# A layer norm with attention and a two-layer local-attention FFN stack: new orders in the first pass, in passes 5 to 7 and in the last FFN step

## The diff under test

There are three groups of edits, all of order, waits and places; the arithmetic stays but for how the last norm is written.

- First pass: the transposed attention weights go to two other PSUM banks than the x transposes use; TensorE's wait for the low parts of the weights moves from ahead of the x transposes to the first projection; VectorE normalises batch 1 after the four rotations of batch 0 instead of amid them.
- Passes 5 to 7: GpSimd waits until VectorE has finished the pass's four rotations before it starts on the weights.
- Last step: the mean is taken by two matmuls straight from the residual, the squares and the variance in two halves, the affine part moves from ScalarE to VectorE and is done once; the turned-back tiles have four PSUM banks instead of two, and other places among silus, FFN and `combine`; batch 6's `combine` moves to GpSimd. VectorE's waits for the loads of x and s, which stood one in each `combine`, now stand all eight ahead of the first.

```diff
@@ -287,3 +287,3 @@
     psT, psO = C.psP[:, 0:512], C.psP[:, 512:1024]
-    w_bank = (ring[0], ring[1], psT)
+    w_bank = (psS[0], psS[1], psT)
     qkT_bank = (psT, psP[0])
@@ -370,2 +370,4 @@
                     pool.tensor_tensor(dst[:, :, :, 1], src[:, :, :, 0], tab[:, :, :, 1], ALU.mult).then_inc(S["t2_done"], 1)
+            if isinstance(i, int) and B - 3 <= i < B:
+                pool.wait_ge(S["rot_done"], TT * (i + 1))
             if isinstance(i, int) and i == B - 3:
@@ -584,3 +586,3 @@
                 maxima(i, 3)
-            if has_next(i, front):
+            if has_next(i, front) and back:
                 normal(i + 1)
@@ -601,2 +603,4 @@
                 first_rotation(dve, 1)
+            if has_next(i, front) and not back:
+                normal(i + 1)
         statistics(0)
@@ -625,4 +629,2 @@
             last.then_inc(S["w_tr"], 1)
-        pe.wait_ge(S["id_bf"], 1)
-        pe.wait_ge(S["w_lo"], 3)
 
@@ -639,2 +641,5 @@
             tok = slice((t % TT) * P, (t % TT + 1) * P)
+            if isinstance(i, int) and i == 0 and t in (0, TT):
+                pe.wait_ge(S["id_bf"], 1)
+                pe.wait_ge(S["w_lo"], 3 if t else 2)
             if t < 2:
@@ -802,3 +807,3 @@
              "pT_sb0 pT_sb1 o_ps o_hi o_lo wo_ps x_attn h_sum mean_ps d_done sqF_done sq_sum var_ps lnF_done rstdF_done hn_done affine_done "
-             "f_hi f_lo w1_ps gelu_done u_done u_hi u_lo u_lo_last w2_ps x_ffn y_ps silu_done prod_done sum_done out_done").split()
+             "f_hi f_lo w1_ps gelu_done u_done u_hi u_lo u_lo_last w2_ps x_ffn y_ps silu_done prod_done sum_done prod_side sum_side mean_end sq_end scaled out_done").split()
     S = {n: sem(n) for n in names}
@@ -807,3 +812,3 @@
     xs_in = [sem(f"xs_in{b}") for b in range(B)]
-    y_of = (psP[:, N:2 * N], psS[:, N:2 * N])
+    y_of = (psP[:, N:2 * N], psS[:, N:2 * N], psP[:, 0:N], psS[:, 0:N])
 
@@ -887,2 +892,8 @@
 
+    def last_parts(b, few):
+
+        g = xT[:, b, 0:2 * X1].rearrange("p (k c) -> p k c", k=KD)[:, few, 0:N].rearrange("p k (t d) -> p k t d", t=TT)
+        x, s = (xs[:, j, b].rearrange("p t (k d) -> p k t d", k=KD)[:, few] for j in range(2))
+        return g, x, s
+
     def first_high(act):
@@ -934,3 +945,6 @@
             out = io["out"][b].rearrange("(t p) d -> p t d", p=P)
-            ge(sp, S["sum_done"], b + 1)
+            if b == B - 2:
+                sp.wait_ge(S["sum_side"], 1)
+            else:
+                ge(sp, S["sum_done"], b + 1 - (b == B - 1))
             if b < B - 1:
@@ -939,3 +953,3 @@
                 sp.dma_start(out[:, :, 0:P], xs[:, 0, b, :, 0:P]).then_inc(S["out_done"], 16)
-                ge(sp, S["sum_done"], B + 1)
+                ge(sp, S["sum_done"], B)
                 sp.dma_start(out[:, :, P:], xs[:, 0, b, :, P:]).then_inc(S["out_done"], 16)
@@ -989,2 +1003,9 @@
                 scale(i, 3)
+            if not attn:
+                pool.wait_ge(xs_in[B - 2], 32)
+                ge(pool, S["silu_done"], KD * (B - 1))
+                g, x, s = last_parts(B - 2, slice(0, KD))
+                pool.tensor_tensor(g, g, s, ALU.mult).then_inc(S["prod_side"], 1)
+                pool.wait_ge(S["prod_side"], 1)
+                pool.tensor_tensor(x, g, x, ALU.add).then_inc(S["sum_side"], 1)
             if attn:
@@ -1052,3 +1073,3 @@
             ge(act, S["y_ps"], n + 1)
-            act.activation(xT[:, b, c * X1:c * X1 + N], y_of[n % 2], ACT.Silu).then_inc(S["silu_done"], 1)
+            act.activation(xT[:, b, c * X1:c * X1 + N], y_of[n % 4], ACT.Silu).then_inc(S["silu_done"], 1)
 
@@ -1096,6 +1117,7 @@
                 act.preload_act_table_set(SILU)
-                for n in range(9):
+                for n in range(6):
                     silu(n)
-                square()
-                silu(9)
+                ge(act, S["d_done"], i)
+                for k in range(KD):
+                    act.activation(sqF[:, k, :], dF[:, k], ACT.Square).then_inc(S["sq_end"], 1)
                 act.preload_act_table_set(NLE)
@@ -1103,6 +1125,5 @@
                 act.preload_act_table_set(SILU)
-                high_f()
-                for k in range(KD):
-                    affine(k)
-                for n in range(10, 14):
+                ge(act, S["hn_done"], i)
+                act.activation(fhi[:, :, :], dF, ACT.Copy).then_inc(S["f_hi"], 1)
+                for n in range(6, 10):
                     silu(n)
@@ -1114,3 +1135,3 @@
                 act.preload_act_table_set(SILU)
-                for n in range(14, 2 * B):
+                for n in range(10, 2 * B):
                     silu(n)
@@ -1214,7 +1235,5 @@
 
-            n = b + few.start + 1
+            n = b + few.start + 1 - (b == B - 1)
             ge(dve, S["silu_done"], KD * b + few.stop)
-            ge(dve, xs_in[b], 32)
-            g = xT[:, b, 0:2 * X1].rearrange("p (k c) -> p k c", k=KD)[:, few, 0:N].rearrange("p k (t d) -> p k t d", t=TT)
-            x, s = (xs[:, j, b].rearrange("p t (k d) -> p k t d", k=KD)[:, few] for j in range(2))
+            g, x, s = last_parts(b, few)
             dve.tensor_tensor(g, g, s, ALU.mult).then_inc(S["prod_done"], 1)
@@ -1276,12 +1295,17 @@
                 less_mean()
+                for b in range(B):
+                    dve.wait_ge(xs_in[b], 32)
                 combine(0)
-                sum_squares()
-                combine(1)
-                normalize()
-                ge(dve, S["affine_done"], KD * i)
+                ge(dve, S["rstdF_done"], i)
+                for k in range(KD):
+                    dve.tensor_tensor(dF[:, k], dF[:, k], psF[:, 0:N], ALU.mult).then_inc(S["scaled"], 1)
+                for k in range(KD):
+                    dve.wait_ge(S["scaled"], k + 1)
+                    last = dve.tensor_scalar(dF[:, k], dF[:, k], W.gcol[:, lf, k:k + 1], W.bcol[:, lf, k:k + 1], ALU.mult, ALU.add)
+                last.then_inc(S["hn_done"], 1)
+                ge(dve, S["f_hi"], i)
                 dve.tensor_tensor(flo[:, :, :], dF, fhi[:, :, :].bitcast(F32), ALU.subtract).then_inc(S["f_lo"], 1)
-                combine(2)
-                combine(3)
+                combine(1)
                 gated(i, 0, lf, attn)
-                combine(4)
+                combine(2)
                 for j in range(1, HT):
@@ -1289,7 +1313,7 @@
                     u_low(i, j - 1, attn)
-                    if j == 3:
-                        combine(5)
+                    if j in (2, 3):
+                        combine(j + 1)
                 u_low(i, HT - 1, attn)
                 add_ffn(i, 0, lf)
-                combine(6)
+                combine(5)
                 combine(7, slice(0, 1))
@@ -1471,5 +1495,5 @@
             ge(pe, S["x_ffn"], KD * (B + b) + (c + 1 if b == B - 1 else KD))
-            ge(pe, S["silu_done"], n - 1)
+            ge(pe, S["silu_done"], n - 3)
             for t in range(TT):
-                last = pe.transpose(y_of[n % 2][:, t * P:(t + 1) * P], xT[:, b, c * X1 + t * P:c * X1 + (t + 1) * P], ident[:, :])
+                last = pe.transpose(y_of[n % 4][:, t * P:(t + 1) * P], xT[:, b, c * X1 + t * P:c * X1 + (t + 1) * P], ident[:, :])
             last.then_inc(S["y_ps"], 1)
@@ -1491,9 +1515,15 @@
 
-                for n in range(4):
+                for n in range(2):
                     turned_back(n)
-                mean(i)
-                for n in range(4, 10):
+                for k in range(KD):
+                    ge(pe, S["x_attn"], KD * (i - 1) + k + 1)
+                    last = pe.matmul(psF[:, 0:N], ones[:, :], xT[:, B - 1, k * (X1 - 1):k * (X1 - 1) + N], start=(k == 0), stop=(k == KD - 1))
+                last.then_inc(S["mean_ps"], 1)
+                for n in range(2, 6):
                     turned_back(n)
-                variance(i)
-                for n in range(10, 14):
+                for k in range(KD):
+                    ge(pe, S["sq_end"], k + 1)
+                    last = pe.matmul(psF[:, N:2 * N], ones[:, :], sqF[:, k, :], start=(k == 0), stop=(k == KD - 1))
+                last.then_inc(S["var_ps"], 1)
+                for n in range(6, 10):
                     turned_back(n)
@@ -1501,4 +1531,7 @@
                     hidden(i, j, attn)
-                ge(pe, S["x_attn"], KD * i)
+                    if 2 <= j < 4:
+                        turned_back(2 * j + 6)
+                        turned_back(2 * j + 7)
                 down(i, 0, range(HT))
+                ge(pe, S["silu_done"], 12)
                 down(i, 1, range(0, 3))
```

More of the change, by code:

```diff
@@ L1276, in step @@
                 less_mean()
+                for b in range(B):
+                    dve.wait_ge(xs_in[b], 32)
                 combine(0)
-                sum_squares()
+                ge(dve, S["rstdF_done"], i)
[6 more added lines that the diff above has]
+                ge(dve, S["f_hi"], i)
+                dve.tensor_tensor(flo[:, :, :], dF, fhi[:, :, :].bitcast(F32), ALU.subtract).then_inc(S["f_lo"], 1)
                 combine(1)
```

(7 more changed lines are left out.)

## The computation

```python
# x: (8, 512, 256) f32
def _L0_attn_ref(x, w_q, w_k, w_v):
    q, k, v = (einsum('bmd,ed->bme', x, w) for w in (w_q, w_k, w_v))
    q_rot, k_rot = _rotate(q, cos, sin), _rotate(k, cos, sin)
    scores = einsum('bqd,bkd->bqk', q_rot, k_rot) / sqrt(d)
    attn = softmax(where(causal, scores, -inf))
    return einsum('bqk,bkd->bqd', attn, v)

def _layer(x, wqkv, qs, ksc, wo, lg, lb, w1, b1, w2, b2):   # run for 2 layers
    h = shift_token(x)
    q, k, v = to_heads(split(h @ wqkv, 3))                   # 8 heads of 64
    q, k = rotary_xpos(l2norm(q) * qs, l2norm(k) * ksc)
    o = local_attention(q, k, v)                             # windows of 128, own and previous
    x = x + o @ wo
    h = shift_token(x)
    mu, var = h.mean(-1), h.var(-1)
    h = (h - mu) / sqrt(var + 1e-05) * lg + lb
    a, g = split(h @ w1 + b1, 2)
    return x + (a * gelu(g)) @ w2 + b2

xn = _layernorm(x, axis=-1)
s = _L0_attn_ref(xn, w_q, w_k, w_v)
g = _silu(_L0_ffn_ref(xn, ...))                              # the two layers above
return x + s * g
```

## The kernel as it stood

| what | before |
|---|---|
| time, median of 3 runs | 1428.98 us (1427.89 to 1430.09) |
| time of the profiled execution | 1429.2 us |
| its span in the trace | 1427.3 us |
| TensorE matmul busy | 1374.4 us (96%) |
| VectorE busy | 967.2 us (68%) |
| ScalarE busy | 876.4 us (61%) |
| GpSimd busy | 763.8 us (54%) |
| DMA, mean over the span | 23 GB/s, 33.33 MB |

### One profiled run, no edit

The page is one execution under the profiler, slowest core; times in us unless marked ns, Lnnn a source line. Parts: engine busy times, 40 slices in busy tenths (PEclk is TensorE's granted clock), DMA queues, the critical chain, the costliest instruction groups (busy, mean ns, idle before and its releaser), DMA issues.

```text
span 1427.3 us, 24111 instructions
## 1 busy us (share of the span) xinstructions
PE 1374.4 (96%) x7740; PEld 1050.6 (74%) x7740; DVE 967.2 (68%) x2671; ACT 876.4 (61%) x2223; POOL 763.8 (54%) x522
## 2 busy tenths in 40 slices
PE   6999997999999999999999999999999999999987
PEld 5777775777777777777777767777777777777766
DVE  5878667767666666666666777676767676766657
ACT  3556656475757574747576676656575757574764
POOL 2335767373737382837374746565564747373710
PEclk9999999999999999999999999999999999999998
DMA  7011100000000000000001010000000000000036
GB/s 219 30 59 56 59 30 1 0 1 0 0 0 0 0 0 0 0 0 0 0 1 59 2 60 1 1 0 0 0 0 0 0 0 0 0 0 0 0 128 226
DMA packets 35243, 33.33 MB, mean 23 GB/s; under 512 B 8364, under 2 KB 32896, under 8 KB 35200
## 3 DMA queue, kind: packets, MB, share of 16 engines
q1 hardware_dynamic: 35200, 32.79, 7.2%
HBM read 24.39 MB, written 8.39 MB: 23 GB/s over the span
## 4 chain that ended last, share of the span: by engine, by line
PE 77%; ACT 11%; DVE 5%; issue 4%; POOL 2%; DMA 0%; ACTq 0%; SPq 0%; DVEq 0%; POOLq 0%
PE l_psF L1394 9%; PE l_psP L837 9%; PE l_ring L837 9%; PE l_ring L1394 8%; PE l_ring L1464 7%; ACT l_att L1068 7%; PE l_psP L1448 6%; PE l_psF L1482 6%; PE l_psS L1405 5%; PE l_psS L1417 4%; PE l_ring L648 3%; PE l_psF L1434 2%; PE l_psP L683 1%; PE l_psS L666 1%; ACT L1158 1%
## 5 line engine op out<-in xcount | busy, mean ns | idle before, releaser
L950 POOL TENSOR_TENSOR l_att<-l_att 128x1024 f32<-128x1024 f32 x64 | 153.1, 2403 | 318.0 <-DVE l_att L875 318.0
L1002 POOL TENSOR_TENSOR l_att<-l_att,l_rinv 128x1024 f32<-128x1024 f32 x64 | 126.6, 1978 | 70.3 <-DVE l_rinv L1238 69.7
L1048 ACT ACTIVATE l_att<-l_psP 128x384 f32<-128x384 f32 (+1 forms) x128 | 70.2, 548 | 121.1 <-PE l_psP L1448 120.6
L1243 DVE COPY l_att<-l_psP 128x384 f32<-128x384 f32 (+1 forms) x128 | 78.8, 616 | 86.7 <-PE l_psP L1448 83.6
L1448 PE MATMUL l_psP<-ident,l_att 128*128 128x128 f32 x896 | 124.8, 280 | 2.0 <-DVE l_att L1243 1.5
L1448 PEld LDWEIGHTS l_psP<-ident,l_att 128*128 128x128 f32 x896 | 98.9, 141 | 32.4 <-issue 28.2
L957 POOL TENSOR_TENSOR l_att<-l_att,l_rn 128x1024 f32<-128x1024 f32 x64 | 120.9, 1910 | 0.7 <-ACT l_rn L856 0.5
L1068 ACT ACTIVATE l_att<-l_psF,l_nb 128x256 f32<-128x256 f32 x256 | 117.8, 482 | 2.1 <-DVE l_nb L1231 2.1
L966 POOL TENSOR_TENSOR l_u_lo<-l_att,l_u_hi 128x512 fp32r<-128x512 f32 x75 | 96.0, 1292 | 39.0 <-ACT l_u_hi L1043 38.7
L1464 PE MATMUL l_ring<-l_att 128*64 128x256 f32 (+1 forms) x1024 | 112.3, 362 | 2.0 <-ACT l_att L1048 1.4
L1231 DVE CUSTOM_DVE_ANT_0 l_psF<-l_psF,w_mask 128x256 f32<-128x256 f32 x256 | 101.0, 454 | 16.4 <-issue 16.4
(11 more groups left out here) (209 smaller groups left out, 4039.6 us busy)
## 6 DMA issues: line engine op xcount, KB each, us to landing
a_tables<-in_x SPq DMA_DIRECT2D x8, 512.0 KB, 4.3
scratch_s<-a_o SPq DMA_DIRECT2D x8, 512.0 KB, 3.2
l_att<-in_x SPq DMA_DIRECT2D x8, 512.0 KB, 8.6
l_att<-scratch_s SPq DMA_DIRECT2D x8, 512.0 KB, 8.9
out_dram<-l_att SPq DMA_DIRECT2D x7, 512.0 KB, 7.8
aw_stage<-in_wqkv SPq DMA_DIRECT2D x2, 768.0 KB, 6.1
l_att<-in_wqkv SPq DMA_DIRECT2D x2, 768.0 KB, 5.7
w_w_raw<-in_w SPq DMA_DIRECT2D x2, 640.0 KB
```

What stands on the lines that cost most here:

```text
L950: pool.tensor_tensor(rot[:, t, :], rot[:, t, :], t2[t % 2], ALU.add).then_inc(S["added"], 1)
L1002: pool.tensor_tensor(pr, pr, along(inv, 2 * P), ALU.mult).then_inc(S["p_done"], 1)
```

## Timing with the edit

The edit cost 0.96% of the run time.

| what | before | after |
|---|---|---|
| time, median | 1430.02 us (6 runs) | 1443.18 us (6 runs, 1442.15 to 1445.28) |
| ratio after / before | | 1.0096, 95% interval 1.0083 to 1.0109 |
| profiled execution, its span | 1429.2 us, 1427.3 us | 1442.56 us, 1440.8 us |
| first residual add of the last step | 1377.16 us | 1369.00 us |
| first FFN matmul of the last step | 1395.42 us | 1402.00 us |

The change made the kernel slower by about 13.2 us. By the marks of the two traces, everything ahead of the last step became 8.2 us shorter (1377.16 to 1369.00), and the last step became 21.7 us longer: 71.8 us (1369.00 to 1440.8) instead of 50.1 (1377.16 to 1427.3). Of this, 14.7 us lie between the first residual add and the first FFN matmul (33.0 us instead of 18.3), and 6.9 us behind that matmul (38.8 us instead of 31.9).

A forecast was written before the change was run, and what follows sets the result against it. TensorE was taken to bound nearly the whole kernel. Last step 14.5 us longer (12.8 before the FFN's first matmul, 1.7 more), beginning 4.2 and passes 5 to 7 2.8 shorter: +7.5, so 1436.5 us, range 1430 to 1442.

The forecast's parts named there:

- the landing of its loads: Last step: 8.39 MB of x and s begin near 1377 us, at 327 GB/s landed near 1402.5.
- what lies behind the first FFN matmul: Last step: transposes moved in among the FFN's matmuls and later silus add an estimated 1.7 us.
- The main cause: Last step: VectorE waits for all eight loads before its first combine, so the FFN's first matmul starts 12.8 us later.
- From the end of the wait to the first FFN matmul: Last step: combine (two of 1.23 us), scaling 1.28, affine part 0.9, rounding copy about 1.05; matmul near 1408.2.
- The beginning and passes 5 to 7: Beginning: idle time and batch 1's normalisation leave the chain, 4.2 us off; passes 5 to 7: TensorE's waits shrink, 2.8 off.
- The gain in the norm chain: Last step: the new norm chain would be some 6 us shorter, but stands behind VectorE's wait for the loads.

## Review

### Why the prediction had the direction and the cause right, and the size too small

The kernel was forecast to go from 1429 to 1436.5 us, with a range up to 1442, and took 1443.18 us. The range missed: two terms of the last step, the landing of its loads and what lies behind the first FFN matmul, were too small, the second by far the more.

**The main cause: right.** The forecast was that VectorE, which now waits for all eight loads of x and s ahead of its first combine, would hold up the norm that stands behind that combine in its order. It did: VectorE stood idle for 23.1 us, until the last load had landed, and TensorE for 23.4 us, until the FFN's input was ready. With one wait in each combine, and all else of the change kept, the kernel took 1421.69 us, 21.5 us less than with the eight waits in front. With the eight waits put into the kernel before, and nothing else changed, that kernel went from 1430.01 to 1450.59 us. Both runs say the same: the place of these waits costs some 21 us, by itself more than the whole loss of 13.2 us.

**The landing of the loads: a term mis-sized by 1.7 us.** The forecast had 25.5 us, from 8.34 MB moved in 25.5 us before. The loads took 27.2 us, from the end of the last attention product at 1368.86 to the end of the wait at 1396.05. The forecast took that rate from a window of the kernel before, 1377.0 to 1402.5 us, that ended ahead of the last load and held bytes of stores: there, too, the last load, issued at 1395.34, landed 8.9 us later, at 1404.2, which is 27.2 us after the last attention product. A wait for the last load also holds the thin end, in which 1394 to 1396 us of the changed kernel brought 112 and 12 GB/s; from 1371 to 1392 the rate was 351 GB/s. The Trainium skill, "DMA: Bandwidth & Descriptors", section "Specifications", gives a limit of about 358 GB/s of HBM for a core; these loads stay under it with 351, but the kernel before moved 393 GB/s from 26.4 to 31.5 us and 384 from 1404.3 to 1408.0, so it is no limit for every stretch of these traces. From the end of the wait to the first FFN matmul, 5.7 us were forecast and 5.95 measured (1396.05 to 1402.00). So this matmul came 14.7 us later after the residual add than before, not 12.8.

**Behind the first FFN matmul: the step that failed, +1.7 us forecast, +6.9 measured.** The forecast counted the transposes moved in among the FFN's products and the later silus. It put two things at nothing.
- GpSimd's share. Batch 6's combine was moved to GpSimd, where it meets VectorE's combines in the tail. VectorE's 128x1024 addition then ended at 1430.66 us, 1.1 us after GpSimd's first operation ended at 1429.56, and its 128x512 product at 1433.40, 0.54 us after GpSimd's second at 1432.86: to judge by these ends, each waited for the end of GpSimd's operation and did its work behind it. The last transposes of TensorE waited 4.1 us for the addition behind them instead of 0.8. With GpSimd's two operations cut to two elements for each partition, the wait was 0.8 again and the kernel took 1440.17 us, 3.0 us less. The Trainium skill, "SBUF — State Buffer", sections "Who interferes with whom" and "SBUF: two separate sides", states that a VectorE instruction with two SBUF inputs contends with a GpSimd instruction that reads SBUF, and that whichever starts first holds the shared ports for its whole length; the trace agrees, with 3.30 us for 1.23 and 2.82 for 0.69.
- The clock. TensorE was idle for 23.4 us ahead of the FFN, and the granted clock stood at its lower level (0.50, 1.2 GHz) when it began again. The first of the FFN's six steps took 4.69 us (1402.00 to 1406.69) instead of 3.57 (1395.42 to 1398.99), which is 1.1 us more; the mean granted clock of that step was 0.58 instead of 0.79. The last transposes, behind the wait of 4.1 us, ran at 0.50 instead of 1.00 and took 1.11 us instead of 0.66. No run holds the clock apart from the waits.

The rest is as forecast in kind: two pairs of transposes inside the FFN, 0.8 us each (1412.30 to 1413.09, 1415.97 to 1416.76), and a wait of 0.4 us for a late silu. With 3.3 us of longer wait for the addition and 1.6 us of lower clock, that makes up the 6.9 us.

**The beginning and passes 5 to 7: near in size, in part by luck; 7.0 us forecast, 8.1 measured.** Alone, these edits took the kernel from 1430.01 to 1421.95 us. For the first pass the forecast was that 1.46 us of idle TensorE and the 2.99 us normalisation of batch 1 leave the chain, 4.2 us in all. The transposes of batch 1 start at 29.07 us instead of 33.03, so the pass gives 4.0, but not by these parts. VectorE's first addition of a rotation starts 2.0 us earlier (18.84 instead of 20.87) and its last ends 3.3 us earlier (27.09 instead of 30.44), so the normalisation gave about 1.3 us: of the seven operations from that first addition on, six took 1.2 to 1.3 us with GpSimd's products beside most of them, where before five took 0.7. The last 0.6 us are TensorE's, whose granted clock was 0.50 from 26.4 to 31.5 us before and 1.00 from 22.0 to 29.1 us in the changed kernel. TensorE's waits for rotations in passes 5 to 7 fell from 4.8 to 0.3 us, and by pass 8 the lead was 7.0 us: these passes give about 3.1 (2.8 forecast). The last 1.1 us appear in the first attention step of the second part, where the granted clock of TensorE was 0.76 in 249 to 256 us before, and 1.00 in the same 7 us of the changed kernel (242 to 249). That this clock belongs to the change is not shown: in the changed kernel with GpSimd's two operations cut to two elements for each partition it was 0.76 there again, and in the kernel before with only the eight waits moved it was 1.00.

**The gain in the norm chain: real, but given back.** A norm chain about 6 us shorter was forecast for the last step. With one wait in each combine it showed: the first FFN matmul came 12.5 us after the residual add instead of 18.3, 5.8 us earlier. Yet this kernel took 1421.69 us, and the kernel with the old last step and the same beginning 1421.95, a difference well inside the spread of either. Behind the first FFN matmul the new last step needs 38.5 us (1381.06 to 1419.6) instead of 31.9, for the reasons above: the collision with GpSimd, the transposes inside the FFN, and again the lower clock after an idle TensorE (0.62 from 1381.0 to 1385.5 us).

### What to carry to other kernels

A wait put ahead of an engine's program holds all that the engine does later, so a wait for data belongs directly ahead of the operation that reads the data; here eight waits drawn together cost 21 us, while with one wait in each combine only the first waited for its load, 0.75 us. Price such a wait by the landing of the last transfer, with the start and the thin end of the stream, and not by the mean rate: the kernel before already showed this landing, 27.2 us after the release, where the rate gave 25.5. Before moving work from VectorE to GpSimd, look at which VectorE operations run at that time and what waits for them: the moved work was off the path, but it stretched VectorE's operations that were on it, 1.23 to 3.30 us and 0.69 to 2.82.

### What the runs showed of the hardware that was not expected

VectorE and GpSimd did not share the time of two operations; the later one waited, to judge by the ends, and it went both ways. VectorE's 128x512 product, 0.69 us elsewhere, began at 1430.58 us in GpSimd's second operation and ended 0.54 us after it, after 2.82 us. GpSimd's two operations of 128x1024 elements began at 1426.89 and 1429.65, while VectorE's operations ran to 1427.33 and 1430.66, and ended 2.23 and 2.20 us behind those ends. Cut to two elements for each partition, they still took 0.49 and 1.18 us, and ended 0.05 and 0.07 us behind the end of the VectorE operation that ran when they began.
